# Three stored parts per tensor instead of six stacked copies: the DRAM round trip of queries and keys in a one-core tower kernel

## Chip, cores and metric

One core of one Trainium2 chip runs the whole program. The metric is device time in microseconds (us) of one execution; the kernel before has a median of 2843.19 us over 3 runs.

## What is computed

A tower of three stages over 2048 tokens of 192 channels: two Mamba blocks on token embeddings, one attention-free state-space block with 64 states, then a feed-forward block with four nested experts that holds a 12-head attention. The edit lies in that attention, whose core in the reference is:

```python
h = jnp.einsum('becn,becf->bnf', dispatch, h)
x_mlp, x_qkv = (h[..., :MLP_HID], h[..., MLP_HID:])
qkv = x_qkv.reshape(B, N, 3, NUM_HEADS, HEAD_DIM).transpose(2, 0, 3, 1, 4)
q, k, v = (qkv[0], qkv[1], qkv[2])
scale = HEAD_DIM ** (-0.5)
attn = jax.nn.softmax(jnp.einsum('bhqd,bhkd->bhqk', q, k) * scale, axis=-1)
x_attn = jnp.einsum('bhqk,bhkd->bhqd', attn, v)
```

Here the 2048 tokens are one sequence of the block, there are 12 heads, and a head has 16 channels.

## The kernel before

TensorE multiplies in bf16 in the score products, and one bf16 number is too coarse for them. So each fp32 query and key is split into three bf16 parts (high, middle, low), and the product is built from six pairs of parts, `PAIRS`: high by high, high by middle, middle by high, middle by middle, high by low, low by high. One matmul does all six at once: it contracts over 96 rows (`KR`), six groups of 16 channels. Group j holds part `PAIRS[j][0]` of the queries and part `PAIRS[j][1]` of the keys. Three more rows, 96 to 98, carry the negated row maximum (against ones on the key side).

How the operands come to be. Queries and keys of 12 heads are 384 channels in four tiles of 96 (six heads by 16 channels), made in the order `TILES` = (2, 0, 3, 1): keys of heads 0 to 5, queries of heads 0 to 5, keys of heads 6 to 11, queries of heads 6 to 11. For each tile and each of four chunks of 512 tokens PE projects (L1304), ACT writes the high part (L716), DVE the rest (L980), ACT the middle part (L710) and POOL the low part (L539), which raises `f_qk_lo`. The parts lie in SBUF as 96 partitions; the stack wants 16 channels of each of four heads in the same 16 partitions, so they go through DRAM. The sync engine SP (L425 and on) waits per tile for `f_qk_lo` and issues six stores of 384 KB (L429), one per row group, into `qk_parts` of shape (2, 12 heads, 96 rows, 2048). After the second tile it waits until all twelve stores have landed (L433, L434) and issues, on the same queue, the load of the keys of the first group of four heads (`load_k`, L325: 96 partitions, 1536 KB) and four loads of queries, one per chunk (`load_q`, L329: 96 partitions, 384 KB each). Then it goes on to the stores of tiles three and four.

What waits for them. PE computes the values of the first eight token blocks (L1313), then waits for the keys (`f_kload[0]`) and the first query chunk (`f_qfirst[0]`). It then runs a first pass over the scores that only finds row maxima: 64 matmuls (L1329), each reduced by DVE (L986) out of a ring of three PSUM banks, with the other eight value blocks between them. After that come 12 attention steps (three head groups g by four query chunks c). In each, PE makes the transposed scores (L1358), ACT takes exp (L732), PE multiplies with the values (L1342), and the maxima of the following step are found alongside. At a step's end DVE writes the maxima into `c_row`, SP carries them in three small copies to rows 96 to 98 (L442), and PE's next score matmul waits for these.

Later loads are POOL's (L542 to L551): keys of group 1 when all stores have landed; then, after ACT has finished the exps of step (g, c), the queries of (g + 1, c); after the last chunk of g = 0 the keys of group 2. PE waits for query chunks 1 to 3 of a new group together before it enters that group's loop.

Of the kernel before, what the change touches and what calls it, by code (L numbers as in the profile page):

```python
# [14 lines left out]
BF16 = mybir.dt.bfloat16  # L15
# [6 lines left out]
L = 2048  # L22
# [5 lines left out]
CK = 512  # L28
# [23 lines left out]
HEADS, HD = 12, 16  # L52
# [3 lines left out]
HG = 4  # L56
NG = HEADS // HG
KT = L // P
PARTS = 3
TILES = (2, 0, 3, 1)  # L60
PAIRS = ((0, 0), (0, 1), (1, 0), (1, 1), (0, 2), (2, 0))
KR = len(PAIRS) * HD
SEARCH_BITS, SEARCH_ROUNDS = 5, 6
V_RING = 5
# [3 lines left out]
def build(nc, x, emb, norm_w, w_in, conv_w, conv_b, x_proj, dt_w, dt_b, a_log, d_skip, w_out, ffn, consts, out):  # L68


    with ExitStack() as ctx:
# [3 lines left out]
        def sem(name):  # L75
            return ctx.enter_context(nc.semaphore(name))
# [68 lines left out]
        for k in range(NB):  # L145
# [24 lines left out]
        k_stack = [region[:, 6 * L:8 * L].bitcast(BF16).rearrange("p (h t) -> p h t", h=HG),  # L170
                   scratch[:, 2 * L:4 * L].bitcast(BF16).rearrange("p (h t) -> p h t", h=HG)]
        q_stack = spare[:].bitcast(BF16)

        def q_cols(c, head, n, at=0):
            return bass.ds(c * (HG * CK) + (head * CK + at), n)
# [8 lines left out]
        qk_part = [(scratch[0:CH, 3 * L // 2 * t:3 * L // 2 * (t + 1)] if t < 2 else  # L184
                    region[0:CH, r0 + 2 * RW + 3 * L // 2 * (t - 2):r0 + 2 * RW + 3 * L // 2 * (t - 1)]).bitcast(BF16).rearrange(
                        "p (a t) -> p a t", a=PARTS) for t in range(4)]
# [6 lines left out]
        o_sb = scratch[0:CH, 0:4 * L].rearrange("p (i t) -> p i t", i=4)[:, 0:2]  # L193
        c_dram = nc.dram_tensor("c_rows", (NB, ATT_N, L), F32, kind="Internal").ap()
        d_dram = nc.dram_tensor("delta_rows", (NB, 2, DI, CK), F32, kind="Internal").ap()
        qk_dram = nc.dram_tensor("qk_parts", (2, HEADS, KR, L), BF16, kind="Internal").ap()


        s_const = sem("s_const")
# [87 lines left out]
        f_qk_store = [sem(f"f_qk_store{tile}") for tile in range(4)]  # L287
# [25 lines left out]
        f_kload = [sem(f"f_kload{g}") for g in range(NG)]  # L313
        f_qfirst = [sem(f"f_qfirst{c}") for c in range(NC)]
        f_qload = [sem(f"f_qload{c}") for c in range(NC)]

        def ck(c):
            return slice(c * CK, (c + 1) * CK)
# [3 lines left out]

        def load_k(eng, g):

            eng.dma_start(k_stack[g % 2][0:KR], qk_dram[1, HG * g:HG * g + HG].rearrange("h r t -> r h t")).then_inc(f_kload[g], 16)  # L325

        def load_q(eng, g, c):

            eng.dma_start(q_stack[0:KR, q_cols(c, 0, HG * CK)].rearrange("r (h t) -> r h t", h=HG),  # L329
                          qk_dram[0, HG * g:HG * g + HG, :, ck(c)].rearrange("h r t -> r h t")).then_inc(f_qload[c] if g else f_qfirst[c], 16)  # L330

        block = ctx.enter_context(nc.Block())

# [9 lines left out]
        def _(sp):  # L343
# [30 lines left out]
            for k in range(NB):  # L374
                n, pairs = BLOCK_N[k], PAIRS_OF[k]
# [49 lines left out]
            for t, tile in enumerate(TILES):  # L425
                side, half = tile // 2, tile % 2
                sp.wait_ge(f_qk_lo, NC * (t + 1))
                for j, pair in enumerate(PAIRS):
                    sp.dma_start(qk_dram[side, 6 * half:6 * half + 6, HD * j:HD * j + HD, :],  # L429
                                 qk_part[t][:, pair[side], :]).then_inc(f_qk_store[t], 16)  # L430
                if t == 1:

                    sp.wait_ge(f_qk_store[0], 16 * len(PAIRS))  # L433
                    sp.wait_ge(f_qk_store[1], 16 * len(PAIRS))  # L434
                    load_k(sp, 0)
                    for c in range(NC):
                        load_q(sp, 0, c)
# [18 lines left out]
        def _(pool):  # L456
# [83 lines left out]
                                       ALU.subtract).then_inc(f_qk_lo, 1)  # L540

            for t in range(4):  # L542
                pool.wait_ge(f_qk_store[t], 16 * len(PAIRS))

            load_k(pool, 1)
            for g in range(NG - 1):
                for c in range(NC):
                    pool.wait_ge(f_p, 2 * KT * (NC * g + c + 1) + P0)
                    load_q(pool, g + 1, c)
                if g + 2 < NG:  # L550
                    load_k(pool, g + 2)  # L551
# [198 lines left out]
        def _(dve):  # L750
# [59 lines left out]
            for k in range(NB):  # L810
                n, pairs = BLOCK_N[k], PAIRS_OF[k]
# [190 lines left out]
                dve.tensor_scalar(xa[:, g, bass.ds(c * CK, CK)], bank[:, 4, :], 1.0, None, ALU.mult).then_inc(f_attn, 1)  # L1002
            max_dve(0)
            for t in range(4):
                dve.wait_ge(f_qk_store[t], 16 * len(PAIRS))
            for g in range(NG):
                with dve.Fori(0, NC - 1) as c:
                    max_dve(c + (g * NC + 1))
# [33 lines left out]
        def _(pe):  # L1042
# [55 lines left out]
            for k in range(NB):  # L1098
                n, R, pairs = BLOCK_N[k], BLOCK_R[k], PAIRS_OF[k]
# [246 lines left out]
            def attn_pe(step, g, c, ahead):  # L1346

                for kt in range(KT):

                    ms = list(range(4 * kt + 4, 4 * kt + 8)) if kt < KT - 1 else []  # L1350
                    if kt == 0:
                        if ahead:
                            max_pe(step + 1, *ahead, range(4))
                        pe.wait_ge(f_qrow, (step + 1) * 48)
                    for half in range(2):
                        pe.wait_ge(f_p, step * (2 * KT) + (2 * kt + half - 1 + P0))
                        for h in range(2 * half, 2 * half + 2):
                            ins = pe.matmul(bank[:, h, :], k_stack[g % 2][0:KR + 3, h, kt * P:(kt + 1) * P],  # L1358
                                            q_stack[0:KR + 3, q_cols(c, h, CK)], start=True, stop=True)
                        ins.then_inc(f_st, 1)  # L1360
                        if ahead:
                            max_pe(step + 1, *ahead, ms[half:half + 1])
                    if ahead and kt == KT - 1:
                        max_end(step + 1)
                    if kt:
                        values(step, g, kt - 1)
                    if ahead:
                        max_pe(step + 1, *ahead, ms[2:])
                values(step, g, KT - 1)
            pe.wait_ge(f_k_pad, 2)  # L1370
            pe.wait_ge(f_kload[0], 16)
            pe.wait_ge(f_qfirst[0], 16)
            for b in range(KT // 2):
                max_pe(0, 0, 0, range(8 * b, 8 * b + 8))
                value_rows(KT // 2 + b)
# [2 lines left out]
            for g in range(NG):  # L1378
                for c in range(1, NC):
                    if g:  # L1380
                        pe.wait_ge(f_qload[c], 16 * g)
                    else:
                        pe.wait_ge(f_qfirst[c], 16)
                with pe.Fori(0, NC - 1) as c:
                    attn_pe(c + g * NC, g, c, (g, c + 1))
                if g < NG - 1:
                    pe.wait_ge(f_kload[g + 1], 16)
                    pe.wait_ge(f_qload[0], 16 * (g + 1))
                    attn_pe(g * NC + NC - 1, g, NC - 1, (g + 1, 0))
                else:  # L1390
                    attn_pe(g * NC + NC - 1, g, NC - 1, None)
# [119 lines left out]
```

## Time and profile before

| | |
|---|---|
| median of 3 runs | 2843.19 us (2843.05 to 2844.39) |
| the profiled execution: its time, its span | 2850.3 us, 2848.5 us |
| PE busy | 2453.9 us (86%) |
| DVE busy | 2236.8 us (79%) |
| ACT busy | 2040.8 us (72%) |
| POOL busy | 1538.4 us (54%) |
| stretch from the first store of parts to the first attention step | 2007 to 2111 us |
| the 12 attention steps | about 2111 to 2720 us |

The busy shares are averages over stages. The table says little about the edit, which touches DMAs only; what they cost is read from the stretches in which an engine stands still until one of them lands.

### The profile page before, as it was taken

How to read it: one execution, taken by the hardware profiler on the slowest of the kernel's cores; microseconds unless marked ns; L12 is line 12 of the kernel's file. 1: busy time of each engine (PE TensorE's matmuls, PEld its weight loads, DVE VectorE, ACT ScalarE, POOL GpSimd, SP SyncE). 2: the span in 40 equal slices, each digit the busy share in tenths (PEclk: the TensorE clock that was granted, in tenths of full speed). 3: DMA queues.
4: the chain of work that ended last, by engine and by line, in shares of the span. 5: the costliest groups of instructions: out<-in, count | busy, mean ns of one | idle time of the engine just before them, and what ended most of it. 6: DMA issues, size and time to landing. Idle time of an engine off the chain costs nothing.

```text
span 2848.5 us, 42774 instructions
## 1 busy us (share of the span) xinstructions
PE 2453.9 (86%) x11674; PEld 1064.9 (37%) x11674; DVE 2236.8 (79%) x2608; ACT 2040.8 (72%) x3299; POOL 1538.4 (54%) x845
## 2 busy tenths in 40 slices
PE   5888988888899788888888888885599989999998
PEld 2244433444433444444444444433232222222233
DVE  4689966799955899999999999957288778888422
ACT  1799955899826999999999999932226556666720
POOL 2289951599902899999999999934300000000000
PEclk9799998899998999999999999995769999999999
DMA  3212100322002111211211111120320010000000
GB/s 54 58 51 68 46 19 0 94 58 59 31 0 55 50 37 37 59 35 37 59 35 35 37 37 36 35 52 0 113 87 6 12 29 12 6 7 0 1 0 22
DMA packets 64881, 104.53 MB, mean 37 GB/s; under 512 B 15852, under 2 KB 23023, under 8 KB 64688
## 3 DMA queue, kind: packets, MB, share of 16 engines
q1 hardware_dynamic: 62320, 95.47, 12.1%
q0 software_dynamic: 2464, 7.87, 1.3%
q8 instruction: 48, 0.79, 0.1%
q14 instruction: 49, 0.40, 0.0%
HBM read 77.20 MB, written 16.52 MB: 33 GB/s over the span
## 4 chain that ended last, share of the span: by engine, by line
PE 48%; ACT 22%; DVE 13%; issue 12%; DMA 3%; SPq 1%; ACTq 1%; DVEq 1%; POOL 0%; POOLq 0%
ACT region L647 12%; PE bank L1212 8%; ACT weights L671 7%; DVE region L902 7%; PE bank L1329 7%; PE bank L1196 6%; PE bank L1358 5%; PE bank L1342 5%; PE bank L1108 3%; PE bank L1229 2%; PE bank L1448 2%; PE bank L1399 1%; PE bank L1141 1%; DVE region L827 1%; DMA spare<-c_row 1%
## 5 line engine op out<-in xcount | busy, mean ns | idle before, releaser
L498 POOL TENSOR_TENSOR region<-region,c_row 128x1024 f32<-128x1024 f32 x576 | 1249.2, 2205 | 52.1 <-DVE region L902 50.7
L902 DVE TENSOR_TENSOR_SCAN region<-weights,state,bank 128x512 f32<-128x512 f32 x864 | 1028.6, 1260 | 23.2 <-PE bank L1212 21.1
L647 ACT ACTIVATE region<-scratch,spare 128x384 f32<-128x384 f32 x1344 | 794.6, 607 | 11.6 <-PE bank L1212 10.5
L1212 PE MATMUL bank<-ident,region 128*128 128x128 f32 x4608 | 641.6, 283 | 157.3 <-ACT region L647 146.9
L1212 PEld LDWEIGHTS bank<-ident,region 128*128 128x128 f32 x4608 | 502.6, 143 | 641.3 <-DVE region L902 474.9
L1196 PE MATMUL bank<-region,fold 128*64 128x512 f32 x2304 | 632.7, 629 | 30.9 <-DVE region L868 26.5
L986 DVE TENSOR_REDUCE max_part<-bank 128x1 f32<-128x512 f32 x768 | 478.3, 683 | 129.4 <-PE bank L1329 128.9
L732 ACT ACTIVATE scratch<-bank 128x1024 f32<-128x1024 f32 x384 | 372.9, 1021 | 230.3 <-PE bank L1358 230.1
L671 ACT ACTIVATE weights<-scratch,a 128x512 f32<-128x512 f32 x576 | 410.5, 713 | 11.4 <-DVE region L902 11.0
L671 ACT ACTIVATE weights<-spare,a 128x512 f32<-128x512 f32 x576 | 412.4, 716 | 3.4 <-DVE region L902 3.3
L902 DVE TENSOR_TENSOR_SCAN region<-weights,bank 128x512 f32<-128x512 f32 x288 | 328.3, 1202 | 30.0 <-PE bank L1212 22.0
L329 POOL DMA_DIRECT2D spare<-qk_parts x8 | 5.5, 681 | 417.8 <-ACT scratch L732 417.8
L1329 PE MATMUL bank<-region,spare 96*128 96x512 bf16 x512 | 192.6, 424 | 38.3 <-DMA spare<-qk_parts 33.6
L1342 PE MATMUL bank<-scratch,region 128*32 128x512 f32 x1536 | 205.1, 611 | 0.4 <-ACT scratch L732 0.4
L1358 PE MATMUL bank<-spare,region 99*128 (+1 forms) x512 | 158.1, 396 | 13.5 <-DMA spare<-c_row 11.7
L1196 PEld LDWEIGHTS bank<-region,fold 128*64 128x64 f32 x2304 | 115.7, 136 | 142.6 <-issue 91.6
L478 POOL TENSOR_TENSOR region<-scratch,spare 128x384 f32<-128x384 f32 x192 | 162.4, 847 | 4.3 <-ACT scratch L640 4.0
L466 POOL TENSOR_TENSOR region<-region,scratch 128x1536 f32<-128x1536 f32 x6 | 20.5, 3440 | 260.8 <-ACT scratch L589 260.8
L1108 PE MATMUL bank<-region,weights 96*128 96x512 f32 x288 | 140.8, 650 | 0.0
L1329 PEld LDWEIGHTS bank<-region,spare 96*128 (+1 forms) x512 | 43.3, 101 | 190.0 <-DVE max_part L986 115.4
L1329 PE MATMUL bank<-scratch,spare 96*128 96x512 bf16 x256 | 90.6, 401 | 5.9 <-DMA spare<-qk_parts 3.5
L1108 PEld LDWEIGHTS bank<-region,weights 96*128 96x128 f32 x288 | 59.7, 210 | 84.2 <-issue 82.4
(200 smaller groups left out, 1787.5 us busy)
## 6 DMA issues: line engine op xcount, KB each, us to landing
c_row<-c_rows SPq DMA_DIRECT2D x384, 128.0 KB, 2.8
spare<-region SPq DMA_DIRECT2D x12, 384.0 KB, 6.3
scratch<-region SPq DMA_DIRECT2D x12, 384.0 KB, 6.8
delta_rows<-region SPq DMA_DIRECT2D x6, 768.0 KB, 4.1
spare<-delta_rows SPq DMA_DIRECT2D x6, 768.0 KB, 8.1
scratch<-delta_rows SPq DMA_DIRECT2D x6, 768.0 KB, 8.3
qk_parts<-scratch SPq DMA_DIRECT2D x12, 384.0 KB
qk_parts<-region SPq DMA_DIRECT2D x12, 384.0 KB
```

The lines of the kernel that those rows point to most:

```text
L498: pool.tensor_tensor(group[:, :, 0:CK], group[:, :, 1:CK + 1], c_row[:, i, :].unsqueeze(1).broadcast_to([P, 2, CK]), ALU.mult).then_inc(s_ ...
L647: act.activation(bu_t[:, i, b, :, m, :], dtu_t[:, 4 * c + b], ACT.Copy, scale=b_t[:, bass.ds(s * 2 + ((4 * c + b) * n + 2 * i + m), 1)]).t ...
L671: act.activation(a_slot[:, (UNITS * i + u_) % A_SLOTS, :], d_rep[c % 2][:, u_, :], ACT.Exp, scale=a_sb[k][:, u_, bass.ds(s + i, 1)]).then_ ...
L732: act.activation(p_slot[:, 2 * (kt % 2) + half], bank[:, 2 * half:2 * half + 2, :], ACT.Exp).then_inc(f_p, 1)
L902: dve.tensor_tensor_scan(h_slot[:, NJ * i + j, half, 1:CK + 1], a_slot[:, (UNITS * i + u_) % A_SLOTS, :], bn(BU_BANK + (UNITS * i + u_) % ...
L986: dve.tensor_reduce(max_part[:, m // 4, m % 4:m % 4 + 1], bank[:, 5 + m % MAX_RING, :], AX_X, ALU.max).then_inc(f_mred, 1)
L1108: ins = pe.matmul(bn(b), w_in_sb[:, i, m * P:(m + 1) * P], xn[:, i, ck(c)], start=i == 0, stop=i == 1)
L1196: ins = pe.matmul(bank[D64 * half:D64 * half + D64, j, :], fold[:], h_slot[:, NJ * i + j, half, 0:CK], start=first, stop=last, tile_positi ...
L1212: ins = pe.transpose(bank[:, BU_BANK + (UNITS * i + u_) % BU_BANKS, b * P:(b + 1) * P], bu_t[:, i, b, u_].rearrange("p n d -> p (n d)"), i ...
L1329: pe.matmul(bank[:, 5 + m % MAX_RING, :], q_stack[0:KR, q_cols(c, head, P, qt * P)], k_stack[g % 2][0:KR, head, r * CK:(r + 1) * CK], star ...
L1342: ins = pe.matmul(bank[32 * h:32 * h + 32, 4, :], v_sb[:, kt, HG * g + h, :], p_slot[:, 2 * (kt % 2) + h // 2, h % 2, :], start=kt == 0, s ...
L1358: ins = pe.matmul(bank[:, h, :], k_stack[g % 2][0:KR + 3, h, kt * P:(kt + 1) * P], q_stack[0:KR + 3, q_cols(c, h, CK)], start=True, stop=True)
```

## The change

The DRAM tensor `qk_parts` holds three row groups per head (48 rows) and not six, so each tile is stored with three DMAs. The order of `PAIRS` is changed so that the stack's query side is the parts 0, 1, 2, 0, 1, 0 and the key side 0, 0, 0, 1, 1, 2. The repetition moves into the loads. Keys take six loads of 16 partitions (256 KB each); a query chunk takes three loads, of 48, 32 and 16 partitions (192, 128 and 64 KB). The bytes loaded are as before; the bytes stored are half. The semaphore counts follow. The matmuls contract over the same 96 rows in another order.

```diff
-PAIRS = ((0, 0), (0, 1), (1, 0), (1, 1), (0, 2), (2, 0))
+PAIRS = ((0, 0), (1, 0), (2, 0), (0, 1), (1, 1), (0, 2))
+Q_RUNS = ((0, 3), (3, 2), (5, 1))
...
-        qk_dram = nc.dram_tensor("qk_parts", (2, HEADS, KR, L), BF16, kind="Internal").ap()
+        qk_dram = nc.dram_tensor("qk_parts", (2, HEADS, PARTS * HD, L), BF16, kind="Internal").ap()
...
-            eng.dma_start(k_stack[g % 2][0:KR], qk_dram[1, HG * g:HG * g + HG].rearrange("h r t -> r h t")).then_inc(f_kload[g], 16)
+            for j, pair in enumerate(PAIRS):
+                eng.dma_start(k_stack[g % 2][HD * j:HD * j + HD],
+                              qk_dram[1, HG * g:HG * g + HG, HD * pair[1]:HD * pair[1] + HD].rearrange("h r t -> r h t")).then_inc(f_kload[g], 16)
...
-            eng.dma_start(q_stack[0:KR, q_cols(c, 0, HG * CK)].rearrange("r (h t) -> r h t", h=HG),
-                          qk_dram[0, HG * g:HG * g + HG, :, ck(c)].rearrange("h r t -> r h t")).then_inc(f_qload[c] if g else f_qfirst[c], 16)
+            for at, n in Q_RUNS:
+                eng.dma_start(q_stack[HD * at:HD * (at + n), q_cols(c, 0, HG * CK)].rearrange("r (h t) -> r h t", h=HG),
+                              qk_dram[0, HG * g:HG * g + HG, 0:HD * n, ck(c)].rearrange("h r t -> r h t")).then_inc(f_qload[c] if g else f_qfirst[c], 16)
...
-                for j, pair in enumerate(PAIRS):
-                    sp.dma_start(qk_dram[side, 6 * half:6 * half + 6, HD * j:HD * j + HD, :],
-                                 qk_part[t][:, pair[side], :]).then_inc(f_qk_store[t], 16)
+                for part in range(PARTS):
+                    sp.dma_start(qk_dram[side, 6 * half:6 * half + 6, HD * part:HD * part + HD, :],
+                                 qk_part[t][:, part, :]).then_inc(f_qk_store[t], 16)
```

## Rows read from the trace of the kernel before

**Rows 1.** The page's busy slices, each slice being 71.2 us of the span:
```profile
PE   5888988888899788888888888885599989999998
...
PEclk9799998899998999999999999995769999999999
```
**Rows 2.** Chain that ended last, 1990 to 2170 us: start, duration, what:
```profile
2021.55 2.34 SPq L429
...
2030.73 19.08 DMA qk_parts<-scratch
2050.26 10.54 DMA spare<-qk_parts
2061.04 4.37 PE bank L1329 x8
```
**Rows 3.** Waits, 2000 to 2170 us: total, times, longest:
```profile
POOL scratch L325 <- DMA qk_parts<-region: 68.3, 1, 68.3
...
PE bank L1329 <- DMA spare<-qk_parts: 30.2, 1, 30.2
```
**Rows 4.** Timeline of SP's issues, 2000 to 2170 us: start, duration, engine, line:
```profile
2007.40 25.62 SPq L429 DMA_DIRECT2D qk_parts<-scratch  x12
2049.88 0.33 SPq L325 DMA_DIRECT2D region<-qk_parts  x1
2050.26 3.61 SPq L329 DMA_DIRECT2D spare<-qk_parts  x4
2053.91 25.47 SPq L429 DMA_DIRECT2D qk_parts<-region  x12
```
**Rows 5.** Timeline of POOL: last low part of the second tile:
```profile
2013.11 1.15 POOL L539 TENSOR_TENSOR scratch<-scratch 96x512 bf16<-96x512 f32 x1 [0.57 <-ACT scratch L710]
```
**Rows 6.** Stretches: each engine's busy, then PEclk, DMA share, GB/s:
```profile
2012.00:2022.00 10.00, 10.00 (x24) 3.73 (x23) 4.12 (x6) 6.58 (x12) 6.59 (x7) 1.00 0.38 126
...
2070.00:2080.00 10.00, 10.00 (x23) 4.09 (x22) 8.76 (x16) 0.66 (x2) 0.00 (x0) 0.50 0.38 156
```
**Rows 7.** The same view by single microseconds: end of stores, keys and queries loading:
```profile
2047.00:2048.00 1.00, 0.00 (x0) 0.00 (x0) 0.00 (x0) 0.00 (x0) 0.00 (x0) 0.50 0.25 102
2048.00:2049.00 1.00, 0.00 (x0) 0.00 (x0) 0.00 (x0) 0.00 (x0) 0.00 (x0) 0.50 0.11 45
...
2054.00:2055.00 1.00, 0.00 (x0) 0.00 (x0) 0.00 (x0) 0.00 (x0) 0.00 (x0) 0.50 1.05 250
```
**Rows 8.** The same, 220 to 229 us, two loads of 64 partitions each:
```profile
225.00:226.00 1.00, 1.00 (x4) 0.00 (x0) 1.00 (x3) 0.65 (x2) 1.00 (x1) 0.50 1.08 217
...
228.00:229.00 1.00, 1.00 (x5) 0.19 (x4) 1.00 (x2) 0.67 (x2) 0.89 (x1) 1.00 1.08 197
```
**Rows 9.** The same, where PE stands still after 2030.8 us:
```profile
2032.00:2033.00 1.00, 0.00 (x0) 0.00 (x0) 0.00 (x0) 0.00 (x0) 0.00 (x0) 1.00 0.40 131
2033.00:2034.00 1.00, 0.00 (x0) 0.00 (x0) 0.00 (x0) 0.00 (x0) 0.00 (x0) 0.63 0.37 127
2034.00:2035.00 1.00, 0.00 (x0) 0.00 (x0) 0.00 (x0) 0.00 (x0) 0.00 (x0) 0.50 0.38 131
```
**Rows 10.** Timeline, first to second head group; in brackets idle time before, and releaser:
```profile
2310.15 0.68 POOL L329 DMA_DIRECT2D spare<-qk_parts  x1 [51.05 <-ACT scratch L732]
2310.41 1.84 SPq L442 DMA_DIRECT2D spare<-c_row  x3
2310.82 0.68 POOL L325 DMA_DIRECT2D region<-qk_parts  x1
...
2314.48 2.00 PE L1329 MATMUL bank<-scratch,spare 96*128 96x512 bf16 x4 [3.51 <-DMA spare<-qk_parts]
...
2320.14 1.03 PE L1358 MATMUL bank<-spare,scratch 99*128 x2 [3.66 <-DMA spare<-c_row]
```
**Rows 11.** Timeline, second to third head group:
```profile
2519.77 0.68 POOL L329 DMA_DIRECT2D spare<-qk_parts  x1 [51.34 <-ACT scratch L732]
2520.01 2.23 SPq L442 DMA_DIRECT2D spare<-c_row  x3
...
2523.96 0.82 PE L1329 MATMUL bank<-region,spare 96*128 96x512 bf16 x3 [3.36 <-DMA spare<-qk_parts]
...
2525.54 1.06 PE L1358 MATMUL bank<-spare,region 99*128 x2
```
**Rows 12.** DMA issues, 2305 to 2315 us: KB each, us from issue to landing:
```profile
region<-qk_parts POOLq DMA_DIRECT2D x1, 1536.0 KB, 9.8
spare<-qk_parts POOLq DMA_DIRECT2D x1, 384.0 KB, 3.9
spare<-c_row SPq DMA_DIRECT2D x3, 4.0 KB, 7.4
```

More of the change, by code:

```diff
@@ L427, in _ @@
                 sp.wait_ge(f_qk_lo, NC * (t + 1))
-                for j, pair in enumerate(PAIRS):
-                    sp.dma_start(qk_dram[side, 6 * half:6 * half + 6, HD * j:HD * j + HD, :],
-                                 qk_part[t][:, pair[side], :]).then_inc(f_qk_store[t], 16)
+                for part in range(PARTS):
+                    sp.dma_start(qk_dram[side, 6 * half:6 * half + 6, HD * part:HD * part + HD, :],
+                                 qk_part[t][:, part, :]).then_inc(f_qk_store[t], 16)
                 if t == 1:
-                    sp.wait_ge(f_qk_store[0], 16 * len(PAIRS))
-                    sp.wait_ge(f_qk_store[1], 16 * len(PAIRS))
+                    sp.wait_ge(f_qk_store[0], 16 * PARTS)
+                    sp.wait_ge(f_qk_store[1], 16 * PARTS)
                     load_k(sp, 0)
@@ L542, in _ @@
             for t in range(4):
-                pool.wait_ge(f_qk_store[t], 16 * len(PAIRS))
+                pool.wait_ge(f_qk_store[t], 16 * PARTS)
             load_k(pool, 1)
@@ L1004, in _ @@
             for t in range(4):
-                dve.wait_ge(f_qk_store[t], 16 * len(PAIRS))
+                dve.wait_ge(f_qk_store[t], 16 * PARTS)
             for g in range(NG):
@@ L1370, in _ @@
             pe.wait_ge(f_k_pad, 2)
-            pe.wait_ge(f_kload[0], 16)
-            pe.wait_ge(f_qfirst[0], 16)
+            pe.wait_ge(f_kload[0], 16 * len(PAIRS))
+            pe.wait_ge(f_qfirst[0], 16 * len(Q_RUNS))
             for b in range(KT // 2):
@@ L1380, in _ @@
                     if g:
-                        pe.wait_ge(f_qload[c], 16 * g)
+                        pe.wait_ge(f_qload[c], 16 * len(Q_RUNS) * g)
                     else:
-                        pe.wait_ge(f_qfirst[c], 16)
+                        pe.wait_ge(f_qfirst[c], 16 * len(Q_RUNS))
                 with pe.Fori(0, NC - 1) as c:
@@ L1386, in _ @@
                 if g < NG - 1:
-                    pe.wait_ge(f_kload[g + 1], 16)
-                    pe.wait_ge(f_qload[0], 16 * (g + 1))
+                    pe.wait_ge(f_kload[g + 1], 16 * len(PAIRS))
+                    pe.wait_ge(f_qload[0], 16 * len(Q_RUNS) * (g + 1))
                     attn_pe(g * NC + NC - 1, g, NC - 1, (g + 1, 0))
```

## Prediction

> **What bounds the kernel now.** I read the page's slices first. PE is busy in eight or nine tenths of nearly every slice; the exceptions that matter here are two slices of five tenths around 1994 to 2136 us [rows 1]. The chain of work that ended last says what stands there: after SP's stores the chain runs through a store's landing for 19.08 us, then through a query load for 10.54 us, and only then does PE start its maximum pass at 2061.04 [rows 2]. The list of waits gives the same as PE's loss: it sat idle 30.2 us, once, until a load of `qk_parts` landed [rows 3]. No engine computes in this time, so whatever shortens it shortens the kernel, one for one, up to the moment at which PE's earlier work ends: 2061.04 - 30.2 = 2030.8.
>
> SP's timeline splits the 30.2 us. Stores of tiles one and two are issued from 2007.40 on; keys and queries are issued from 2049.88, since SP waits for all twelve stores [rows 4]. So the stores take up the time to 2049.9 and the loads the other 11.2 us. Are the stores bound by bytes or by their start? The second tile is complete at 2013.11 + 1.15 = 2014.3 [rows 5], 35 us before they land. The stretches show the DMA engines at a steady share of 0.38, which is six of sixteen, moving 126 GB/s [rows 6]; near the end it is 0.25 (four of sixteen) and 102 GB/s, and the data ends at about 2048.3 [rows 7]. The stores are bound by their bytes on few engines. The outer dimension of the store is six heads, which fits six engines, and the edit keeps it.
>
> **The stores.** Twelve stores become six. Data flows from about 2009 to 2048.3, 39.3 us for 4.72 MB. Half the bytes at the same mean rate take 19.65 us. The data of tile one alone would then last until about 2019, after tile two is ready at 2014.3, so the queue does not run dry between them. The loads are issued at 2049.88 - 19.65 = 2030.2. The other end of the range: the stores of tiles three and four ran at 156 GB/s without the four-engine tail [rows 6]; at that rate 2.36 MB need 15.1 us and the loads are issued at 2009 + 15.1 + 1.5 (landing) = 2025.6. I take 2030.2, as the same tiles from the same SBUF region did that.
>
> **The issues.** SP issues 9 DMAs ahead of the data PE waits for, not 2. One key load took 0.33 us to issue [rows 4], so seven more are some 2.5 us; 256 KB at the present rate is 1.05 us of data, so issue runs ahead of it and is hidden. If this cover failed it would cost at most those 2.5 us.
>
> **The loads.** This is the open term. Key and first query load, 1.97 MB, now flow at about 250 GB/s (7.9 us) into 96 partitions [rows 7]; issue to PE's start is 11.2 us. Afterwards the keys come in six pieces of 16 partitions, the queries in pieces of 48, 32 and 16. No row shows a large load into 16 partitions. Loads into 64 partitions with all engines busy (share 1.08) move only 197 to 217 GB/s [rows 8]: fewer partitions, less rate at the same number of busy engines. One bound is no effect, 250 GB/s, because the pieces follow each other in one queue and may overlap. The other is a rate in proportion to partitions: 197 x 16/64 = 49 GB/s. I take the straight line through 96 partitions (250) and 64 (197): 1.66 GB/s per partition, so 48 give 171, 32 give 144, 16 give 118. Then keys 1.573 MB / 118 = 13.3 us, queries 0.197/171 + 0.131/144 + 0.066/118 = 1.15 + 0.9 + 0.55 = 2.6 us, together 15.9 us in place of 7.9: +8.0 us. PE starts at 2030.2 + 11.2 + 8.0 = 2049.4, which is 11.6 us earlier than 2061.04.
>
> The rule that speaks against the change is in the Trainium skill, "SBUF — State Buffer", section "Door 1: The DMA port swizzle": a transfer's rate depends on how many of 16 ports its partitions reach, 16 partitions reach four, and it gives 104 GB/s for them and 196 for 64. The 197 GB/s here agrees for 64; no row shows 16. By that page the keys are an estimated 15.1 us and the first queries 2.3 us, +9.5 us in place of +8.0 and a time of about 2831; this lies in the forecast's own case.
>
> **The clock.** PE's granted clock falls from 1.0 to 0.5 of full between 2033 and 2035, some 3 us after it stopped [rows 9], and a maximum pass at 0.50 follows [rows 6]. With a pause from 2030.8 to 2049.4, or even to 2041, it falls all the same, so the pass keeps its length. I book nothing.
>
> **The second group's start.** PE waits 3.51 us for query chunk 3, then stands again until the three row copies land at 2320.14 [rows 10]. These took 7.4 us to land beside a 1536 KB key load issued by POOL right behind the queries [rows 12]; where no key load follows, PE's scores start 5.5 us after SP's issue (2520.01 to 2525.54, not 9.7 us) [rows 11]. With the edit POOL issues three query pieces and then key pieces, 0.68 us each: the last query piece at 2311.5 rather than 2310.15, the first key piece at 2312.2, behind the row copies, which are out by 2312.25. So the copies mostly escape the key data. The last 64 KB query piece lands at its issue plus 3.0 to 3.7 us, 2314.5 to 2315.2, and scores start about 1.6 us later, at 2316.1 to 2316.8 rather than 2320.14. The gain is 3.3 to 4.0 us; if the third copy still meets the first key piece it is 1.5. I take 3.
>
> **The third group's start.** There is no key load, so only the two added POOL issues count: the last query piece is issued 1.36 us later, is smaller, and costs 0.7 to 1.4 us; I take 1. POOL's other query loads (chunks 0 to 2 of both groups) have a whole step of about 51 us before use. Keys of group 1 are issued when all stores have landed, now 68.3 us after POOL began to wait [rows 3]; with half the stores that comes earlier, ahead of the row copies at 2107, and nothing new collides. DVE's wait for the same stores comes after its maximum pass.
>
> **Sum.** 11.6 + 3 - 1 = 13.6 us. The profiled execution's 2850.3 becomes 2836.7; it stands 7.1 us above the median of the runs, 2843.19, and the same subtraction there gives 2829.6.
>
> **Rivals.**
> - *The pieces load as fast as the whole.* For: they share one queue, and twelve stores behind each other show no dips in share [rows 6]. Against: the 64-partition rate. Then +0.3 us for the added completions in place of +8.0: 7.7 us better, 2821.9. With the faster stores too (4.6 us) 2817.3.
> - *The rate is in proportion to partitions* (the other sign). Keys 1.573/49 = 32.1 us, queries 1.33 for each of the three pieces, 36.1 us in all, +28.2 us. PE starts at 2069.6, 8.6 us later than now; at the third group's start the query pieces take 4.0 us of data for the present 1.6 and 1 us more of issue, -3.4 us; and the key pieces at the second group's start at best leave things as they are. 2843.2 + 8.6 + 3.4 = 2855. It decides when the load of keys and first queries takes over 21 us more than now, that is, under about 68 GB/s. Against: 64 partitions give 79% of the rate of 96, not 67%.
> - *The change doesn't do what it says: fewer bytes, but no shorter stores.* If a store cost its issue (2.1 us each for 12 [rows 4]) and not its bytes, six would halve all the same; only the 1.5 us between the last data and the landing are fixed. So this needs a lower rate into the new DRAM layout: at half of 120 GB/s the 19.65 us are gone, loads are +8.0, and the time is 2849. The two batches ran at 126 and 156 GB/s [rows 6]; I put it in with the slow cases.
>
> **How the numbers follow.** Forecast case (loads between 90 and 160 GB/s) 0.55, 2824 to 2836, likeliest 2829.6. Loads nearly undiminished 0.34, 2815 to 2824. Loads at 70 to 90 GB/s, or stores at a lower rate, 0.07, 2836 to 2849. Proportional 0.04, about 2855. The range 2817 to 2837 leaves out the last two and the edge of the second. A measurement of this kernel tells some 0.2% (5.7 us) from no change: faster 0.90, same 0.06, slower 0.04.
>
> **What would show it.** Six stores at share 0.38, and the first key issue at 2026 to 2030: the stores' step. GB/s in the stretch after it, near 118 or near 250: the loads' step. PE's idle time on L1329 near 18.6 us; 11 us would be the first rival, over 30 the second. Row copies landing in about 3 us at the second group's start: that step. I am wrong if the loads' rate is outside 90 to 160 GB/s, or if PE's clock in the maximum pass is no longer 0.50.

## Result and the profile after

The timed comparison gave 2839.3 us (median of 9 runs) against 2849.86 us for the kernel before in the same comparison (9 runs, 2843.05 to 2855.57): ratio 0.9965, 95% interval 0.995 to 0.998. By the ratio that is 10.0 us less, 5.7 to 14.2 by the interval, and by the medians 10.6. A second comparison, on another occasion, gave 0.9956 (0.994 to 0.9973). The forecast gain of 13.6 us lies in both intervals; the forecast time, 2829.6 with a range of 2817 to 2837, does not hold the measured 2839.3.

The page of the profiled execution (2836.5 us) opens so, to be read beside [rows 1]:

```profile
span 2834.4 us, 42801 instructions
...
PE   5888888888989888888888888886699999999998
...
PEclk9799998899998999999999999995769999999999
...
HBM read 77.20 MB, written 11.80 MB: 31 GB/s over the span
```

The span is 14.1 us shorter (2848.5 before), the two slices of five tenths have become six, and 4.72 MB less are written (16.52 before), which is half of what the stores of parts were. The chain that ended last, 1990 to 2120 us (start, duration, what), has the two terms of the prediction in it:

```profile
2014.99 1.98 SPq L433
2017.02 13.15 DMA qk_parts<-scratch
2033.90 13.69 DMA spare<-qk_parts
2047.84 4.37 PE bank L1333 x8
```

Against [rows 2] the stores' part is 5.9 us shorter after its last issue (19.08 to 13.15) and that issue itself is at 2017 and not 2031; the loads' part is longer. SP's timeline, beside [rows 4]:

```profile
2007.38 11.78 SPq L433 DMA_DIRECT2D qk_parts<-scratch  x6
2030.24 2.67 SPq L327 DMA_DIRECT2D region<-qk_parts  x6
2032.95 5.99 SPq L333 DMA_DIRECT2D spare<-qk_parts  x12
2038.98 13.29 SPq L433 DMA_DIRECT2D qk_parts<-region  x6
```

The keys are issued at 2030.24; the prediction said 2030.2. From there to PE's start at 2047.84 is 17.6 us in place of 11.2. PE's wait, 18.6 in the prediction, beside [rows 3]:

```profile
PE bank L1333 <- DMA spare<-qk_parts: 17.1, 1, 17.1
```

The stretches (each engine's busy time, then PEclk, DMA share, GB/s) say why:

```profile
2012.00:2020.00 8.00, 8.00 (x20) 3.06 (x19) 3.36 (x5) 5.44 (x10) 5.17 (x6) 1.00 0.38 131
...
2032.00:2033.00 1.00, 0.00 (x0) 0.00 (x0) 0.00 (x0) 0.00 (x0) 0.00 (x0) 0.88 1.25 184
2033.00:2034.00 1.00, 0.00 (x0) 0.00 (x0) 0.00 (x0) 0.00 (x0) 0.00 (x0) 0.50 1.01 127
2036.00:2037.00 1.00, 0.00 (x0) 0.00 (x0) 0.00 (x0) 0.00 (x0) 0.00 (x0) 0.50 1.06 123
...
2046.00:2047.00 1.00, 0.00 (x0) 0.00 (x0) 0.00 (x0) 0.00 (x0) 0.00 (x0) 0.50 1.15 207
```

The stores run at the same share as in [rows 6] and at nearly the same rate (131 GB/s for 126). Then all sixteen engines are busy (share about 1) but move only 119 to 127 GB/s while the keys' 16-partition pieces load, half of the 250 in [rows 7], and 172 to 207 once query pieces follow. At the second group's start the timeline, beside [rows 10], is:

```profile
2296.37 1.65 POOL L333 DMA_DIRECT2D spare<-qk_parts  x3 [49.10 <-ACT scratch L736]
2296.62 1.84 SPq L446 DMA_DIRECT2D spare<-c_row  x3
2298.01 3.01 POOL L327 DMA_DIRECT2D region<-qk_parts  x6
2302.04 1.78 PE L1333 MATMUL bank<-scratch,spare 96*128 96x512 bf16 x4 [4.85 <-DMA spare<-qk_parts]
...
2303.61 1.06 PE L1362 MATMUL bank<-spare,scratch 99*128 x2
```

From SP's issue of the row copies to PE's scores (L1362) it takes 7.0 us, before 9.7. The wait that PE shows is now the one for the last query piece, and four maximum matmuls follow it. The three copies land 3.3, 3.5 and 5.3 us after their own issues, before 3.8, 7.4 and 8.2; the third lands at 2303.24, only 0.4 us ahead of the scores, so it is still nearly as late as PE.

**Where the 14.1 us went, by stage.** The end of each maximum pass (DVE's reduction into `max_q`) marks the steps. Up to the first one 13.2 us were gained. The second group's change takes 54.4 us, not 57.6 (3.2 gained), the third 53.8, not 53.1 (0.7 lost). The six other steps that begin with a query load sum to 307.2 us and not 304.9 (2.3 lost). The first step gained 0.5, and the rest is equal within 0.2: 13.2 + 3.2 - 0.7 - 2.3 + 0.5 = 13.9. The maximum pass itself lasts 44.2 us in both traces, from PE's start to the end of its reduction.

### The profile page after: what moved, and what is told of

Its sections match the earlier page's. It is cut to its first block, busy times and chain, and to the rows that moved or that the text cites. A ratio compares the mean times of both kernels' runs of the same rounds, so it can differ in the third digit from the quotient of the medians.

```text
span 2834.4 us, 42801 instructions
## 1 busy us (share of the span) xinstructions
PE 2453.5 (87%) x11674; PEld 1066.0 (38%) x11674; DVE 2237.4 (79%) x2608; ACT 2041.2 (72%) x3299; POOL 1552.2 (55%) x871
## 3 DMA queue, kind: packets, MB, share of 16 engines
q1 hardware_dynamic: 61304, 90.75, 12.1%
## 4 chain that ended last, share of the span: by engine, by line
PE 49%; ACT 22%; DVE 13%; issue 10%; DMA 2%; SPq 1%; ACTq 1%; DVEq 1%; POOL 0%
ACT region L651 12%; PE bank L1216 8%; PE bank L1333 7%; ACT weights L675 7%; DVE region L906 7%; PE bank L1200 6%; PE bank L1362 6%; PE bank L1346 6%; PE bank L1233 2%; PE bank L1452 2%; PE bank L1112 2%; PE bank L1403 1%; PE bank L1145 1%; DVE region L831 1%; PE bank L1069 1%
## 5 line engine op out<-in xcount | busy, mean ns | idle before, releaser
L502 POOL TENSOR_TENSOR region<-region,c_row 128x1024 f32<-128x1024 f32 x576 | 1250.4, 2208 | 52.5 <-DVE region L906 51.1
L675 ACT ACTIVATE weights<-scratch,a 128x512 f32<-128x512 f32 x576 | 407.9, 708 | 11.7 <-DVE region L906 11.4
L333 POOL DMA_DIRECT2D spare<-qk_parts x24 | 13.2, 557 | 418.3 <-ACT scratch L736 418.3
L1362 PE MATMUL bank<-spare,region 99*128 (+1 forms) x512 | 156.8, 393 | 14.5 <-DMA spare<-c_row 12.7
```

What stands on the lines that cost most here:

```text
L502: pool.tensor_tensor(group[:, :, 0:CK], group[:, :, 1:CK + 1], c_row[:, i, :].unsqueeze(1).broadcast_to([P, 2, CK]), ALU.mult).then_inc(s_ ...
L675: act.activation(a_slot[:, (UNITS * i + u_) % A_SLOTS, :], d_rep[c % 2][:, u_, :], ACT.Exp, scale=a_sb[k][:, u_, bass.ds(s + i, 1)]).then_ ...
```

## The experiments

A measure that leaves out what happens ahead of the edit is used throughout: from the first store of parts to the end of the span. It is 841.1 us for the kernel before (2848.5 - 2007.4) and 827.0 for the changed one. Except where runs are counted, each experiment is one execution. Those with later keys, with queries behind the row copies, with both sides in runs, and the first of the interleaved kernel ran on another chip than the others; the kernel before took 2853.92 us there in its one run and has no trace from that chip.

**The changed kernel again, timed.**

> The changed kernel as it is, beside the kernel before on one chip. The trace gave 14.1 us less span, the timed comparison 0.9965 (about 10 us). Theory 'the trace is right': the difference is 13 to 14 us in every round. Rival 'part of it was given back in executions without a profile': 8 to 11 us here too.

Measured: 2839.63 us (7 runs) against 2852.23 (11 runs, 2845.22 to 2860.28), 12.6 us less by the medians, 0.9956 (0.994 to 0.9973). The trace has 827.4 us, as the first one of this kernel. The two theories are not told apart: single executions of one kernel spread by 10 to 15 us, wider than the difference between them.

**The kernel before, only its loads cut.**

```diff
-            eng.dma_start(k_stack[g % 2][0:KR], qk_dram[1, HG * g:HG * g + HG].rearrange("h r t -> r h t")).then_inc(f_kload[g], 16)
+            for at, n in ((0, 16), (16, 16), (32, 16), (48, 16), (64, 16), (80, 16)):
+                eng.dma_start(k_stack[g % 2][at:at + n],
+                              qk_dram[1, HG * g:HG * g + HG, at:at + n].rearrange("h r t -> r h t")).then_inc(f_kload[g], 16)
...
```

A query chunk is cut into 48, 32 and 16 partitions, and the semaphore counts follow.

> The kernel before with its six stored copies, only the loads cut as in the change (keys in six loads of 16 partitions, a query chunk in loads of 48, 32 and 16). If the slower loads are due to the cut and not to rows read several times from DRAM: keys flow at 120 to 130 GB/s after issue at 2049.9, PE starts its maximum pass at about 2067.5 (6 us later than 2061.0), and the row copies land about 0.4 us later in each step that has a query load behind them. Rival, the repeated rows cause it: 250 GB/s, PE starts at 2061 to 2062.

The timeline of SP and the stretches:

```profile
2054.03 2.67 SPq L326 DMA_DIRECT2D region<-qk_parts  x6
```

```profile
2059.00:2060.00 1.00, 0.00 (x0) 0.00 (x0) 0.00 (x0) 0.00 (x0) 0.00 (x0) 0.50 0.98 127
2061.00:2062.00 1.00, 0.00 (x0) 0.00 (x0) 0.00 (x0) 0.00 (x0) 0.00 (x0) 0.50 0.99 127
```

PE started at 2071.47, 17.4 us after the issue (17.6 in the changed kernel, 11.2 before). This execution was 4.1 us late at its first store already, so its clock times are read from the issue on. The cut alone makes the loads slow; that rows are read several times from DRAM adds nothing that shows. The cut also has PE's scores 0.1 to 0.4 us later in each of the six steps with a query load. First store to end: 848.0 us, 6.9 more than before.

**Six loads, but each into all 96 partitions; and loads of 32.** The first cuts the keys along heads and columns, and a query chunk into three loads of 96 partitions; the second cuts the keys into three pieces of 32 partitions. The first, set against the kernel just above:

```diff
-            for at, n in ((0, 16), (16, 16), (32, 16), (48, 16), (64, 16), (80, 16)):
-                eng.dma_start(k_stack[g % 2][at:at + n],
-                              qk_dram[1, HG * g:HG * g + HG, at:at + n].rearrange("h r t -> r h t")).then_inc(f_kload[g], 16)
+            for h, lo, hi in ((0, 0, L // 2), (0, L // 2, L), (1, 0, L // 2), (1, L // 2, L), (2, 0, L), (3, 0, L)):
+                eng.dma_start(k_stack[g % 2][0:KR, h, lo:hi], qk_dram[1, HG * g + h, :, lo:hi]).then_inc(f_kload[g], 16)
...
```

> The kernel before, keys again in six loads but each into all 96 partitions (cut along the columns), a query chunk in three loads of 96 partitions. Theory 'the number of destination partitions sets the rate': 240 to 260 GB/s, PE starts at 2061 to 2062. Rival 'the number of DMAs sets it': as with the 16-partition pieces, 120 to 130 GB/s and PE at 2067 or later.

> The kernel before, keys in three loads of 32 partitions, queries cut as in the change. The straight line of the prediction gives 144 GB/s for 32 partitions, so keys take 10.9 us and PE starts at about 2065. If the rate goes with groups of partitions of which 32 reach as many as 64 do, it is 195 to 215 GB/s, keys take 7.7 us, and PE starts at about 2062.

In the stretches, first the cut by columns, then pieces of 32 partitions:

```profile
2055.00:2056.00 1.00, 0.00 (x0) 0.00 (x0) 0.00 (x0) 0.00 (x0) 0.00 (x0) 0.50 0.91 256
2057.00:2058.00 1.00, 0.00 (x0) 0.00 (x0) 0.00 (x0) 0.00 (x0) 0.00 (x0) 0.50 1.07 278
```

```profile
2055.00:2056.00 1.00, 0.00 (x0) 0.00 (x0) 0.00 (x0) 0.00 (x0) 0.00 (x0) 0.50 1.04 209
2057.00:2058.00 1.00, 0.00 (x0) 0.00 (x0) 0.00 (x0) 0.00 (x0) 0.00 (x0) 0.50 1.01 225
```

Six loads of 96 partitions lose nothing: PE starts 10.2 us after the issue (2049.58 to 2059.81), and first store to end is 840.5. So it is the destination's partitions and not the number of DMAs. Three loads of 32 take 12.1 us (2050.90 to 2063.04) at 201 to 225 GB/s, as fast as 64 partitions in [rows 8]. The straight line of the prediction (144 GB/s) is wrong there. First store to end: 844.2 us.

**Keys of the third group asked for one step later, in the kernel before.**

```diff
-                if g + 2 < NG:
-                    load_k(pool, g + 2)
+                    if g == 1 and c == 0:
+                        load_k(pool, 2)
```

> The kernel before; only POOL's load of the third group's keys is issued one attention step later, so nothing follows the last query chunk. If the row copies at the second group's start were late because of that key load: they land in about 3 us instead of 7.4, and PE's scores start about 5.5 us after SP's first issue of the copies (9.73 in the kernel before), 4 us gained. Rival, they are late for another reason of the group change (new keys, PE's slower clock): still 9 to 10 us.

At the second group's start PE's scores came 5.7 us after SP's issue (2317.39 to 2323.09), not 9.7, and the change took 52.2 us, not 57.6: the key load was the cause. But the following step took 57.4 us in place of 49.3 (52.1 in a second trace of the kernel before), and first store to end was 847.6, a loss of 6.5. The timeline shows the same collision, moved:

```profile
2369.38 0.68 POOL L329 DMA_DIRECT2D spare<-qk_parts  x1 [51.56 <-ACT scratch L732]
2369.73 1.84 SPq L442 DMA_DIRECT2D spare<-c_row  x3
2370.05 0.68 POOL L325 DMA_DIRECT2D region<-qk_parts  x1
...
2379.96 1.03 PE L1358 MATMUL bank<-spare,scratch 99*128 x2 [7.81 <-DMA spare<-c_row]
```

I had looked at the step that the load left and not at the one it went to. There too POOL issues it amid the row copies: ACT's last exp releases POOL and DVE's last write to `c_row` releases SP, within 0.4 us of each other. The first copy, issued 0.3 us ahead of the key load, lands in 4.1 us; the second and third, issued behind it, take 8.2 and 8.7.

**The changed kernel, queries asked for behind the row copies.**

```diff
+                    if c < NC - 1:
+                        pool.wait_ge(f_qrow, 48 * (NC * g + c + 2))
                     load_q(pool, g + 1, c)
```

> The changed kernel; POOL asks for query chunks 0 to 2 of the following group only after the three row copies of the running step have landed. If the query pieces are what delays these copies (4.6 us from SP's issue to PE's scores with them, 3.2 without): 3.2 to 3.4 us in all steps, some 7 us less over six steps. Rival: the copies of the first two groups are slower for another reason: still 4.4 to 4.6 us.

Scores came 3.0 to 3.2 us after SP's issue in the six steps. First store to end: 815.6 us, 11.4 less than the changed kernel, and not 7. PE's first scores and the stretches of one step show what I had not counted. First the changed kernel, where SP issues the copies at 2194.96, then this one, where it is 2190.34:

```profile
2199.54 0.60 PE L1362 MATMUL bank<-spare,region 99*128 x2 [2.16 <-DMA spare<-c_row]
...
2196.00:2200.00 4.00, 1.05 (x5) 0.38 (x4) 2.73 (x5) 0.00 (x0) 0.27 (x1) 1.00 0.41 96
2200.00:2204.00 4.00, 4.00 (x12) 1.51 (x11) 2.77 (x5) 2.38 (x3) 0.00 (x0) 0.57 0.00 0
2204.00:2208.00 4.00, 4.00 (x26) 1.01 (x24) 3.38 (x6) 3.10 (x4) 0.00 (x0) 1.00 0.00 0
```

```profile
2193.55 0.60 PE L1364 MATMUL bank<-spare,region 99*128 x2 [0.79 <-DMA spare<-c_row]
...
2190.00:2194.00 4.00, 2.42 (x15) 0.59 (x7) 3.18 (x6) 0.00 (x0) 0.11 (x1) 1.00 0.02 3
2194.00:2198.00 4.00, 4.00 (x21) 1.08 (x19) 3.70 (x7) 3.73 (x4) 1.54 (x3) 1.00 0.40 98
2198.00:2202.00 4.00, 4.00 (x26) 1.41 (x23) 3.35 (x7) 1.98 (x3) 0.00 (x0) 1.00 0.00 0
```

With the query load beside the copies PE stands still for 2.16 us, and just after it resumes its clock is granted at 0.50 for 3.4 us (0.57 on the mean of four): 12 matmuls in the second stretch, not 26. Without it PE stands 0.79 us and keeps 1.00. This step is 51.0 us in the one case and 48.3 in the other: 1.4 us of waiting and 1.3 us of slow clock. The kernel before has the same dip (its step at 2208 us, 50.6 long), so this is a loss of both kernels. But the wait alone does not decide it. Two of the six steps here were still 51 us long, with waits of 0.60 and 0.82 us and 6.8 us at 0.50; the first of them:

```profile
2241.64 0.61 PE L1364 MATMUL bank<-spare,region 99*128 99x512 bf16 x2 [0.60 <-DMA spare<-c_row]
...
2246.00:2250.00 4.00, 4.00 (x15) 0.87 (x14) 1.78 (x3) 1.02 (x1) 0.00 (x0) 0.52 0.00 0
```

**Both sides of the product in runs.** With other pairs and the queries' parts stored in reverse, keys too load in 48, 32 and 16 partitions.

```diff
-PAIRS = ((0, 0), (1, 0), (2, 0), (0, 1), (1, 1), (0, 2))
+PAIRS = ((2, 0), (1, 1), (0, 2), (1, 0), (0, 1), (0, 0))
...
```

> The changed kernel with the pairs in an order in which both sides are runs of parts (queries stored in reverse order of parts): keys too come in loads of 48, 32 and 16 partitions. Theory 'rate by partitions reached': 48 and 32 partitions flow at about 200 GB/s, 16 at 127: keys 3.9 + 2.6 + 2.1 = 8.6 us instead of about 13, and PE starts about 13.5 us after the first key issue (17.6 in the changed kernel). Rival 'rows read three times from DRAM cost as such': 17 us as before.

PE started 14.9 us after the issue (2035.72 to 2050.57), 2.7 better than the changed kernel, and first store to end was 824.5. The stretches show the keys' 48 partitions, then the 32:

```profile
2040.00:2041.00 1.00, 0.00 (x0) 0.00 (x0) 0.00 (x0) 0.00 (x0) 0.00 (x0) 0.50 1.03 131
2041.00:2042.00 1.00, 0.00 (x0) 0.00 (x0) 0.00 (x0) 0.00 (x0) 0.00 (x0) 0.50 1.05 152
2043.00:2044.00 1.00, 0.00 (x0) 0.00 (x0) 0.00 (x0) 0.00 (x0) 0.00 (x0) 0.50 1.03 217
2044.00:2045.00 1.00, 0.00 (x0) 0.00 (x0) 0.00 (x0) 0.00 (x0) 0.00 (x0) 0.50 1.13 234
```

A load of 48 partitions (131 to 152 GB/s) is slower than one of 32. The expectation of 200 was wrong, and so is any rule by which more partitions are never slower. The rival of 17 us is out as well.

**The stack interleaved, the stores on all engines.** Partition 6r + j holds channel r of pair j; DRAM holds (head, channel), part, tokens.

```diff
-        qk_dram = nc.dram_tensor("qk_parts", (2, HEADS, PARTS * HD, L), BF16, kind="Internal").ap()
+        qk_dram = nc.dram_tensor("qk_parts", (2, HEADS * HD, PARTS, L), BF16, kind="Internal").ap()
...
-                eng.dma_start(k_stack[g % 2][HD * j:HD * j + HD],
-                              qk_dram[1, HG * g:HG * g + HG, HD * pair[1]:HD * pair[1] + HD].rearrange("h r t -> r h t")).then_inc(f_kload[g], 16)
+                eng.dma_start(k_stack[g % 2][j:KR:len(PAIRS)],
+                              qk_dram[1, HG * HD * g:HG * HD * (g + 1), pair[1]].rearrange("(h r) t -> r h t", r=HD)).then_inc(f_kload[g], 16)
...
-                    sp.dma_start(qk_dram[side, 6 * half:6 * half + 6, HD * part:HD * part + HD, :],
+                    sp.dma_start(qk_dram[side, CH * half:CH * half + CH, part, :],
                                  qk_part[t][:, part, :]).then_inc(f_qk_store[t], 16)
...
```

The queries' loads are laid out like the keys', in six pieces of 16 partitions.

> The changed kernel with the stack's rows interleaved: partition 6r + j holds channel r of pair j, so each of six loads writes 16 partitions six apart, over the whole range of 96; and the DRAM rows lie as (head, channel), part, tokens, so that a store's outer dimension is 96 and not 6. Theory 'which partitions are reached, not how many': 230 to 260 GB/s for 16 partitions, PE starts 11 to 12 us after the first key issue. Rival 'how many partitions': 127 GB/s and 17 us. Stores: with 96 outer rows all engines work (share near 1), 2.36 MB at 250 GB/s take under 10 us and end 4 to 6 us after the second tile is ready at 2014.3, so the keys are issued at 2019 to 2022 and not 2030. Rival: the stores stay at share 0.38.

Timeline of SP, waits of PE, and stretches (stores, then key loads):

```profile
2007.06 8.41 SPq L432 DMA_DIRECT2D qk_parts<-scratch  x6
2019.87 3.85 SPq L326 DMA_DIRECT2D region<-qk_parts  x6
```

```profile
PE bank L1332 <- DMA spare<-qk_parts: 1.0, 1, 1.0
```

```profile
2016.00:2018.00 2.00, 2.00 (x6) 0.81 (x5) 0.96 (x2) 1.23 (x3) 1.23 (x2) 1.00 1.01 313
...
2024.00:2026.00 2.00, 1.02 (x6) 1.02 (x7) 0.69 (x1) 1.36 (x4) 1.43 (x3) 1.00 1.05 229
...
2033.00:2034.00 1.00, 0.96 (x3) 0.21 (x2) 1.00 (x3) 0.00 (x0) 0.00 (x0) 0.50 0.42 122
```

The stores run on all engines at 313 GB/s instead of 131 at share 0.38, and the keys are issued 10.4 us earlier than in the changed kernel. The same 16 partitions per load, spread over 96, come in at about 230 GB/s; PE starts 11.6 us after the issue and its 30.2 us of standstill are 1.0. The clock still fell to 0.50 at 2033 (PE had stood another 1.4 us at 2023.6), so the maximum pass ran at the slow clock. First store to end: 799.8 us, 27.2 less than the changed kernel: 16.3 of it up to the end of the first maximum pass, and 12.2 in the six steps with a query load (295.0 us together, not 307.2), where the copies land sooner beside the faster query pieces and PE's scores come 3.5 to 3.9 us after SP's issue, not 4.3 to 4.6; the first step lost 1.3.

**The same stores, neighbouring partitions.** This undoes only the interleaving of the kernel above (`k_stack[g % 2][HD * j:HD * j + HD]`, queries alike).

> Only the stores of x_stride (DRAM rows by head and channel, 96 outer rows), with the stack's pieces side by side again: every load, of keys and of queries, writes 16 neighbouring partitions. Theory 'neighbouring partitions are what slows the loads': keys issued at about 2020 as in x_stride, but 120 to 130 GB/s, 17 to 18 us from first key issue to PE's start, that is about 2037.5. Rival 'the DRAM layout made them fast': PE starts 11.6 us after the issue as in x_stride.

Keys were issued 12.8 us after the first store (2015.03 to 2027.87), as with the interleaved stack (12.8; 22.9 in the changed kernel), but PE started 18.3 us later, at 2046.17, and the stretches have 111 to 127 GB/s:

```profile
2030.00:2032.00 2.00, 1.55 (x4) 0.32 (x2) 0.69 (x1) 1.39 (x3) 1.43 (x2) 1.00 1.08 127
2034.00:2036.00 2.00, 2.00 (x15) 2.00 (x14) 0.00 (x0) 1.09 (x4) 1.04 (x1) 1.00 0.98 111
```

So the new stores alone give the early issue and the spread of the destination gives the fast load. That in the stores it is the outer dimension, and not the order of the DRAM rows that changed with it, rests on the share of busy engines (0.38 to 1.01). The six steps sum to 307.4 us, so the 12.2 us there are the spread's too. First store to end: 817.6 us.

**All together, and the interleaved kernel timed.** The best version adds to the interleaved kernel POOL's wait for the row copies, and the third group's keys behind the first such wait of the second group.

> Interleaved stack and stores over 96 outer rows as in x_stride, query chunks asked for after the row copies as in x_first, and the third group's keys asked for behind the first of those waits. Theory: no row copy meets a load any more; all steps without a group change last 48.3 us with PE's clock at 1.00, the second group's start loses its 54.3 us for 53; from the first store to the end 795 to 799 us (841.1 in the kernel before), and the timed gain on the kernel before is 42 to 48 us. Rival: what x_stride gained in the steps is all there is to gain there, and it stays at 800.

> The interleaved kernel again, timed: its one execution was 45 us below the kernel before, its trace 41.3 us from the first store to the end. Expected 38 to 44 us less; rival, that one execution was a low one: 28 to 35.

The best version took 2807.21 us (5 runs) against 2852.73 (9 runs), ratio 0.9846 (0.9831 to 0.986), 45.5 us less by the medians; first store to end 795.0. The gain is in the expected 42 to 48, the trace in the 795 to 799. Its six steps with a query load are 48.1 to 48.4 us each, all at a clock of 1.00; the first step is still 51.5 and the second group's change 53.8 (53 expected). One of the six reads in the timeline:

```profile
2179.52 1.85 SPq L445 DMA_DIRECT2D spare<-c_row  x3
2182.74 0.60 PE L1363 MATMUL bank<-spare,region 99*128 x2 [0.81 <-DMA spare<-c_row]
2183.07 1.01 POOL L332 DMA_DIRECT2D spare<-qk_parts  x2 [45.26 <-DMA spare<-c_row]
```

The interleaved kernel alone took 2811.79 us (4 runs), 0.9856 (0.984 to 0.9873), 40.9 us less by the medians, inside the expected 38 to 44; its two traces have 799.8 and 805.9 us from first store to end, by steps with and without a clock dip. The intervals of the two overlap, so that the last 4.6 us are a gain in time is likely by the traces and not shown by the runs.

**The kernel before, its trace once more.**

> The kernel before once more, for its trace. If what differs between executions of one kernel lies mostly ahead of the edit: 841 us, give or take 2, from the first store to the end, while the first store may lie anywhere from 2005 to 2015. Rival, it lies in the attention steps: the first store at 2007 to 2008 and 841 spread by more than 4 us.

First store at 2008.05, and 840.1 us from there (841.1 in the first trace). The two traces of this kernel agree, which the first theory asked for; other kernels with an identical program up to that point had their first store anywhere from 2005.6 to 2015.0. Of what single executions differ by, up to 9 us lies ahead of the edit. Not all of it does: in the steps, single ones differ by 1.3 to 3 us by whether and how long the clock dips, and the two traces of the interleaved kernel are 6.1 us apart behind their first store.

## Why the prediction was wrong, point by point

- **What bounds it, and the stores: right.** The 30.2 us of PE's standstill were the place, bytes on six engines the reason, 19.65 us the size: keys were issued at 2030.24 (2030.2 predicted). The kernel with 96 outer rows, whose stores are through 10 us sooner with the same bytes, confirms the cause.
- **The issues: right.** Six key issues took 2.67 us beside data that took far longer.
- **The loads: sign and size nearly right, its rule wrong.** I booked +8.0 us from a straight line between 96 and 64 partitions; measured were +6.4. The line's 118 GB/s for 16 partitions is near the 111 to 131 found, and that is luck: its 144 for 32 was 201 to 234 and its 171 for 48 was 131 to 152. The rate is not a function of the number of partitions: 16 neighbours take 111 to 131, 16 six apart about 230. The Trainium skill, "SBUF — State Buffer", section "Door 1: The DMA port swizzle", goes by the ports reached, 4 for 16 neighbours and 8 for 32 as for 64, at about 27 GB/s a port. That is 108 and 216 GB/s, and the traces come near it for 16, 32 and 64 (197 to 217); 48 neighbours reach the same 8 ports by its formula, and there the measured 131 to 152 decide against it. An estimate from the same 27 GB/s, with a count of mine added, fits better: if the sixteen engines start 1, 3, 2 or 6 partitions apart, I count at most 4, 3, 2 and 2 engines on one port, which gives 109, 145, 218 and 218 GB/s for 16, 48, 32 neighbours and a spread over 96 partitions. That count of sharers is argued, as no run shows which engine writes what; the measured order is the same, though loads into 96 neighbouring partitions ran at 234 to 278.
- **The clock in the first pass: right.** It fell although the pause shrank, and even where the pause was 1.0 us; the pass kept its 44.2 us. (It fell 2.4 us after PE stopped, by [rows 9], and not some 3.)
- **The second and third group's start: the amounts right, one step of the way not.** 3.2 us gained (3 booked), 0.7 lost (1 booked). From SP's issue to PE's scores it was 2.75 us less and 0.5 more. A step's length also holds how long the clock stays at 0.50 (6.8 us in the second group's change of the changed kernel's first trace, 13.7 in its second), and in the second pair of traces (the changed kernel again, the kernel before once more) the same two changes read 0.7 gained and 1.7 lost. Not all copies escaped the key pieces, as I had them do: the third took 5.3 us to land.
- **The six other steps that begin with a query load: missed.** I wrote that these loads "have a whole step of about 51 us before use" and looked only at who uses them. They are issued within 0.4 us of the row copies, for which PE waits; three pieces in place of one make PE's scores 0.2 to 0.5 us later in each step, 2.15 us in all. This term of the sum was put at nothing and was -2.3 us in the first pair of traces (-1.7 in the second). The same reading would have found the larger thing, the clock dip.
- **The sum: this is the step that failed.** The parts add up to 13.6 us, the traces have 14.1, the timed medians 10.6 and 12.6. That the 13.6 came within 0.5 us of the first traces is partly luck: up to the end of the first maximum pass 13.2 us were gained and not 11.6, and the six steps took 2.3 back that I had at nothing; in the second pair of traces the gain from the first store on is 12.7. None of this put the forecast outside its range. The base did: I took the gain off a median of three runs, 2843.19, and let the range come from the loads' rate alone. That median was low: in nine runs, these three among them, the kernel before gave 2849.86, in others 2852.23 and 2852.73, with single runs from 2843 to 2860. The profiled execution's 2850.3, which I had, stood 7.1 us above the three runs and was nearer to the truth; subtracting from it gives 2836.7, inside my range and 2.6 us from what was measured. The range had to carry that disagreement of 7 us and did not. Of the 9.7 us between forecast and result, 6.7 are this base and 3.0 the difference in the gain, by the medians (13.6 - 10.6).

## What to carry to other kernels

When a load is cut into pieces, ask which partitions each piece writes: 16 neighbours halved the rate of all sixteen DMA engines here, the same 16 spread over the range hardly lowered it (about 230 GB/s for 250), and a store whose outer dimension is 6 left ten engines idle (share 0.38) where 96 rows used all (1.01). A bulk load that is issued at the same moment as a small copy that an engine waits for should wait for the copy's landing; moving it by a step isn't enough if it meets the next copy there. And where a profiled execution and the runs shown disagree by a good part of the effect (here 7.1 us beside 13.6), the range starts with that disagreement.

## What the runs showed that I had not expected

- Take in all 14 traces the eight steps that are neither the first, the last nor a group change, 112 in all. Where PE's longest wait at their start was 1.5 us or more, the clock then went to 0.50 in 54 of 59; where it was 0.95 or less, in 9 of 40; between, in 5 of 13. So a short wait makes the dip rarer and does not exclude it, and what else decides is open. A step took 48.1 to 48.4 us with a short wait and no dip, 49.0 to 49.6 with a long wait alone, 50.3 to 51.0 with 3.4 us at 0.50 besides, 51.7 to 52.7 with 6.8 us. The dip costs as much as the wait.
- Which side of a bulk load a small copy is issued on decides when it lands. At the second group's start of the kernel before, the copy issued 0.4 us ahead of POOL's 1536 KB load took 3.8 us, and the two issued 0.2 and 0.9 us behind it, on another queue, 7.4 and 8.2 us, nearly until the load had landed. Its second trace and the kernel with later keys have the same (3.8, 7.8, 8.4 and 4.1, 8.2, 8.7). Alone such a copy takes 1.7 us.
- A DMA with 16 partitions six apart on the destination side works and is as fast as one with 32 neighbours.
